# Dealing one queue's later loads over the sequences of an attention stage, and sharing its first issues between two queues

### What is the reference?

```python
q = jnp.einsum('bte,hde->bhtd', xs, wq)
k = jnp.einsum('bte,hde->bhtd', xs, wk)
v = jnp.einsum('bte,hde->bhtd', xs, wv)
wei = jnp.einsum('bhtd,bhsd->bhts', q, k) * scale
wei = jax.nn.softmax(jnp.where(causal, wei, -jnp.inf), axis=-1)
out = jnp.einsum('bhts,bhsd->bhtd', wei, v)
...
x = _layernorm(x + _L0_attn_ref(x, L0_attn_Wq, L0_attn_Wk, L0_attn_Wv), axis=-1)
x = _layernorm(x + _L0_ffn_ref(x, L0_ffn_router_w, L0_ffn_router_b, L0_ffn_expert_w, L0_ffn_expert_b), axis=-1)
x = _layernorm(x + _L1_attn_ref(x, L1_attn_W, L1_attn_b), axis=-1)
x = _layernorm(x + _L1_ffn_ref(x, ...), axis=-1)
```

### Which lines change?

SyncE's stream is reordered. The loads of x for sequences 4 to 7 and the twelve later loads no longer stand in one block before the pieces of sequence 2. x of sequence 4 goes out before those pieces; then each turn of the loop over the sequences issues maxima, rows and pieces as before, and after them one x load and the loads that `turns` names. The expert bias has a semaphore of its own, and GpSimd's `bias_parts` stands two sequences later. For sequence 0 the work is divided: SyncE issues q's pieces and rows, and ScalarE issues k's pieces and rows. The semaphore of the rows is split in two, one for k and even q heads and one for odd q heads, and TensorE waits for the second only at its second chunk.

```diff
-            for a in range(2):
-                spread_run(b, a, runs[a])
+            for a in range(2 if b > 0 else 1):
+                spread_run(sp, b, a, runs[a])
...
-                for a in range(2):
+                for a in (1, 0) if b > 0 else (0,):
                     for par in range(2):
...
-                        sp.dma_start(dst, pieces_d[b % 2, a, 0:SPREAD[a], par]).then_inc(qk_rows[b % 2], 16)
+                        rows_of(sp, b, a, par)
...
             load_x(3)
             write_pieces(1)
             read_rows(1)
-            for b in range(4, NB):
-                load_x(b)
+            load_x(4)
+            write_pieces(2)
...
-            for dst, src in later:
-                sp.dma_start(dst, src, allow_slow_non_contiguous=True).then_inc(ld_later, 16)
-            write_pieces(2)
+            turns = ((1,), (0,), (2, 3), (4, 5, 6, 7, 8), (9,), (10,), (11,), ())
             for b in range(NB):
                 sp.wait_ge(nmT_sb, b + 1)
                 sp.dma_start(qT[KS:KM, b % KB, 0, :, :], nmT[0:24, :]).then_inc(nm_rows[0], 16)
                 if b + 2 < NB:
                     read_rows(b + 2)
                 if b + 3 < NB:
                     write_pieces(b + 3)
+                if b + 5 < NB:
+                    load_x(b + 5)
+                for i in turns[b]:
+                    sp.dma_start(*later[i], allow_slow_non_contiguous=True).then_inc(ld_e0b if i == 1 else ld_later, 16)
...
             def bias_parts():
-                pool.wait_ge(ld_later, 16 * N_LATER)
+                pool.wait_ge(ld_e0b, 16)
...
-                if s == 2:
+                if s == 4:
                     bias_parts()
...
+            def first_runs():
+                act.wait_ge(part_mid, 1)
+                spread_run(act, 0, 1, 2)
+                act.wait_ge(part_low, 1)
+                spread_run(act, 0, 1, 0)
+
+            def first_rows():
+                act.wait_ge(spread, 96)
+                act.wait_ge(k_ones, 2)
+                for par in range(2):
+                    rows_of(act, 0, 1, par)
...
+                        if s == -2:
+                            act.wait_ge(part_hi, 1)
+                            spread_run(act, 0, 1, 1)
+                        if s == -1:
+                            first_rows()
...
-                if k == 0:
-                    pe.wait_ge(qk_rows[b % 2], 64 * (b // 2 + 1))
+                if k < 2:
+                    pe.wait_ge(qk_rows[k][b % 2], (48, 16)[k] * (b // 2 + 1))
```

More of the change, by code:

```diff
@@ L191, in attention @@
         spread, zeros, k_ones = sem("spread"), sem("zeros"), sem("k_ones")
-        qk_rows = [sem(f"qk_rows{i}") for i in range(2)]
+        qk_rows = [[sem(f"{name}_rows{i}") for i in range(2)] for name in ("k_and_even_q", "odd_q")]
         a_ps, a_max = sem("a_ps"), sem("a_max")
@@ L203, in attention @@
         dve_c, act_c, pool_c = sem("dve_c"), sem("act_c"), sem("pool_c")
-        ld_later, masks = sem("ld_later"), sem("masks")
+        ld_later, ld_e0b, masks = sem("ld_later"), sem("ld_e0b"), sem("masks")
         tables, bias_ok = sem("tables"), sem("bias_ok")
@@ L238, in chunk, with spread_run, rows_of @@
             return u, c, c % 2, [4 * u + j for j in js]
+        def spread_run(eng, b, a, j):
+            (lo, hi), row = RUNS[a][j], sum(h - l for l, h in RUNS[a][:j])
+            eng.dma_start(pieces_d[b % 2, a, row:row + hi - lo].rearrange("i c d (r t) -> (c d r) i t", t=T),
+                          piece[:, b % 2, lo:hi, a, :]).then_inc(spread, 16)
+        def rows_of(eng, b, a, par):
+            rows = slice(64 * par, 64 * par + SPREAD[a] * HD)
+            dst = qT[rows, b % KB, par, :, :] if a == 0 else kT[rows, b % KB, :, :]
+            eng.dma_start(dst, pieces_d[b % 2, a, 0:SPREAD[a], par]).then_inc(qk_rows[1 if a == 0 and par == 1 else 0][b % 2], 16)
         block = ctx.enter_context(nc.Block())
@@ L249, in load_x @@
                              x_in[b].rearrange("(n p) c -> p n c", p=P)).then_inc(ld_x[b], 16)
[L251 to L255, removed]
             def write_pieces(b):
-                at_least(sp, qk_rows[b % 2], 64 * (b // 2))
+                for par in range(2):
+                    at_least(sp, qk_rows[par][b % 2], (48, 16)[par] * (b // 2))
                 for ready, runs in ((part_hi, (2, 1)), (part_mid, (0, 2)), (part_low, (1, 0))):
                     sp.wait_ge(ready, b + 1)
-                    for a in range(2):
-                        spread_run(b, a, runs[a])
+                    for a in range(2 if b > 0 else 1):
+                        spread_run(sp, b, a, runs[a])
             def read_rows(b):
@@ L272, in read_rows @@
                     sp.wait_ge(b_ps, 12 * (b - KB + 1))
-                for a in range(2):
+                for a in (1, 0) if b > 0 else (0,):
                     for par in range(2):
-                        rows = slice(64 * par, 64 * par + SPREAD[a] * HD)
-                        dst = qT[rows, b % KB, par, :, :] if a == 0 else kT[rows, b % KB, :, :]
-                        sp.dma_start(dst, pieces_d[b % 2, a, 0:SPREAD[a], par]).then_inc(qk_rows[b % 2], 16)
+                        rows_of(sp, b, a, par)
             load_x(1)
@@ L313, in _ @@
                     write_pieces(b + 3)
-            sp.wait_ge(ld_later, 16 * N_LATER)
+                if b + 5 < NB:
+                    load_x(b + 5)
+                for i in turns[b]:
+                    sp.dma_start(*later[i], allow_slow_non_contiguous=True).then_inc(ld_e0b if i == 1 else ld_later, 16)
+            sp.wait_ge(ld_later, 16 * (N_LATER - 1))
         N_LDW = 16 * 3
@@ L525, in _ @@
                         inT_out(s + 3)
+                        if s == -2:
+                            first_runs()
                     b, kb = (s - 2, k + 12 - LAG) if k < LAG else (s - 1, k - LAG)
```

### Where does the old version spend its time?

How to read it: one execution, slowest core, us unless ns; L and a number is a source line. 1 busy time by engine, 2 the same in 40 slices (tenths; PEclk the granted TensorE clock), 3 DMA queues, 4 the chain that set the end, 5 groups by cost and what they waited for, 6 DMA issues and landing times.

```text
span 447.1 us, 7807 instructions
## 1 busy us (share of the span) xinstructions
PE 367.8 (82%) x2682; PEld 290.2 (65%) x2697; DVE 294.3 (66%) x837; ACT 200.0 (45%) x434; POOL 200.0 (45%) x305
## 2 busy tenths in 40 slices
PE   5564089899988879766579898999999999999991
PEld 2343056667666555444358776988888888988881
DVE  4156067878886662488899788478548886476543
ACT  2101056667656557466425634244525336333331
POOL 8710042523434333457623325445345666545652
PEclk9879589999999898998979998899999999999997
DMA  4559954244132000000000021112013114112401
GB/s 113 166 151 238 315 150 121 61 122 144 49 111 79 4 3 1 2 0 3 0 1 1 1 51 69 48 24 73 23 48 95 62 36 104 38 36 85 115 4 48
DMA packets 30262, 31.26 MB, mean 70 GB/s; under 512 B 3568, under 2 KB 23408, under 8 KB 30224
## 3 DMA queue, kind: packets, MB, share of 16 engines
q1 hardware_dynamic: 29304, 30.53, 23.7%
q10 hardware_dynamic: 920, 0.25, 0.3%
HBM read 21.99 MB, written 8.59 MB: 68 GB/s over the span
## 4 chain that ended last, share of the span: by engine, by line
PE 41%; DVE 10%; POOL 2%; issue 2%; ACT 1%; ACTq 0%; POOLq 0%; DVEq 0%
PE mm L1673 25%; PE dn L1673 11%; DVE above L1382 3%; PE tr L1673 2%; DVE bst L1436 1%; PE tr L1708 1%; DVE x L1456 1%; DVE thr L1393 1%; POOL act_lo L1237 1%; PE mm L1637 1%; POOL rstd L1208 1%; PE tr L1699 1%; PE tr L1649 1%; DVE met L1390 1%; PE tr L1666 0%
## 5 line engine op out<-in xcount | busy, mean ns | idle before, releaser
L589 DVE TENSOR_REDUCE mx<-abank 128x2 f32<-128x512 f32 (+1 forms) x96 | 64.6, 685 | 48.8 <-PE abank L733 48.4
L387 POOL TENSOR_SCALAR_AFFINE_SELECT probs<-probs 128x1024 f32<-128x1024 f32 x32 | 35.0, 1094 | 87.7 <-ACT probs L473 87.7
L473 ACT ACTIVATE probs<-bbank 128x512 f32<-128x512 f32 x96 | 55.2, 603 | 40.3 <-PE bbank L747 38.3
L1237 POOL TENSOR_TENSOR act_lo<-act_in,act_hi 128x256 fp32r<-128x256 f32 x72 | 53.1, 759 | 26.9 <-ACT act_hi L1348 26.2
L1673 PE MATMUL mm<-hT_hi,w_hi 128*128 128x512 f32 x144 | 58.8, 408 | 0.3 <-DVE half L1580 0.3
L1673 PE MATMUL mm<-hT_lo,w_hi 128*128 128x512 f32 x144 | 57.1, 396 | 0.0
L1673 PE MATMUL mm<-hT_hi,w_lo 128*128 128x512 f32 x144 | 57.0, 396 | 0.0
L747 PE MATMUL bbank<-qT,kT 128*128 128x128 bf16 (+1 forms) x256 | 37.7, 255 | 21.4 <-DMA qT<-nmT 21.3
L1243 POOL TENSOR_TENSOR act_in<-half,uw 128x256 f32<-128x256 f32 x32 | 31.0, 970 | 52.2 <-DVE uw L1596 52.2
L1580 DVE SCALAR_TENSOR_TENSOR half<-half,mm 128x512 f32<-128x512 f32 x36 | 24.7, 685 | 36.6 <-ACT half L1353 36.4
L1348 ACT CAST act_hi<-act_in 128x256 fp32r<-128x256 f32 x72 | 27.6, 405 | 40.8 <-DVE act_in L1599 33.4
(11 more groups left out here) (247 smaller groups left out, 827.1 us busy)
## 6 DMA issues: line engine op xcount, KB each, us to landing
wb<-shares SPq DMA_DIRECT2D x32, 256.0 KB, 3.4
qT<-pieces SPq DMA_DIRECT2D x16, 224.0 KB
pieces<-piece SPq DMA_DIRECT2D x16, 192.0 KB, 4.9
kT<-pieces SPq DMA_DIRECT2D x16, 192.0 KB
x<-in_L_attn_x SPq DMA_DIRECT2D x8, 256.0 KB, 7.2
pieces<-piece SPq DMA_DIRECT2D x16, 128.0 KB, 4.1
out<-x SPq DMA_DIRECT2D x8, 256.0 KB, 2.9
pieces<-piece SPq DMA_DIRECT2D x16, 64.0 KB, 2.8
```

What stands on the lines that cost most here:

```text
L387: pool.affine_select(out=part, in_=part, compare_op=ALU.is_ge, fill=0.0, base=0, pattern=[[0, 8], [1, P]], channel_multiplier=-1).then_inc ...
L473: act.activation(probs[:, u, k % 6, :], bbank[n % 3][:, :], ACT.Exp, scale=SCALE).then_inc(b_exp, 1)
L589: dve.tensor_reduce(mx[:, t, par, pairs[0]:pairs[-1] + 1], abank[n % 2][:, :].rearrange("p (h s) -> p h s", h=len(pairs)), AX.X, ALU.max). ...
L1237: pool.tensor_tensor(act_lo[:, j % 2, at].bitcast(F32R), act_in[:, j % 2, at], act_hi[:, j % 2, at], ALU.subtract).then_inc(lo_ok, 1)
```

### What were the times without the change?

| what | value |
|---|---|
| median of three runs | 450.31 us (448.28 to 451.79) |
| the profiled execution | 449.12 us, span 447.1 us |
| TensorE busy | 367.8 us (82%) |
| TensorE busy between 38 and 56 us | 2.69 us of 18 |
| granted TensorE clock in that stretch | 0.71 |
| DMA engines busy in that stretch | 0.98, at 280 GB/s |
| TensorE busy between 88 and 104 us | 14.53 us of 16 |
| DMA engines busy between 88 and 104 us | 0.35, at 103 GB/s |

### What happened to the run time?

The edit saved 3.8% of the run time.

The changed kernel took 432.69 us, the median of four runs (429.8 to 436.16), against 451.05 us for the kernel before (four runs, 448.28 to 455.43). The ratio is 0.9616, with a 95% interval of 0.9512 to 0.972; it leaves out the one slow run, the 455.43 us of the kernel before. The profiled execution of the changed kernel took 433.8 us with a span of 431.9 us.

What follows compares the result with a forecast made beforehand. The prediction took TensorE as the bound from about 57 us on, with the attention stage still filling before. Gains of 15.0, 1.0, 1.5 and 0.8 us less a 1.5 us cost made 16.8 us: 433.5 us, range 430 to 440.

Steps and rivals of the forecast that it cites:

- The large term: TensorE's wait for sequence 0's negated maxima at 56.57 us falls from 15.88 to about 0.9 us, a gain of 15.0 us.
- The clock term: Matmuls at 56.57 us, behind the long idle stretch, would no longer run at the lower clock: about 0.8 us gained.
- The term for the second wait: TensorE's DMA wait of 1.58 us at 37.25 us: with less queued, perhaps 1.0 us of it goes.
- The term for the first sequence: TensorE's 5.75 us wait at 24.02 us: issuing sequence 0's rows on two queues saves an estimated 1.5 us.
- The cost of dealing: Dealt loads share the DMA engines with pieces and maxima in seven sequences: a loss of 1.5 us in all.
- The danger to the other side: Dealt loads delay each of seven following maxima by 3 us, 21 us against 18.3 of gains: 453 us; slower given 0.02.

### Why was the prediction right?

The time was forecast as 433.5 us (430 to 440) and came out as 432.69. The main cause, as forecast, is SyncE's issue order: SyncE no longer issues the loads for the later layers ahead of transfers that TensorE waits for. Before, TensorE stood 15.88 us for the negated maxima of sequence 0; after, 0.64 us. With the loads dealt over the sequences and the rest of the change undone, the kernel took 433.44 us (ratio 0.9636, 0.9594 to 0.9677). With the loads in their old block, but sequence 0's transfers divided between SyncE and ScalarE and the rows' order and semaphore new, it took 448.48 us (0.9982, 0.9946 to 1.0017).

**The large term was right.** The prediction expected 15.0 us of the wait for sequence 0's maxima to go, worked out from the time at which ScalarE had the maxima ready (38.93 us) and the time that the transfer takes in a running sequence (2.55 us). From the transposition of the maxima to the matmul that uses them the change saved 18.34 - 3.07 = 15.27 us.

**Its reason was told too narrowly.** The prediction counted the delayed maxima alone. When, in the kernel before, only the transfer of the even heads' maxima of sequence 0 was given to ScalarE, the wait for it fell to 2.77 us, and yet the kernel took 453.25 us (ratio 1.0057, 1.0031 to 1.0083): TensorE stood 14.34 us later on, for the rows of sequence 2, whose pieces also stood behind the loads. The change gains because it takes the loads out from in front of both. The trace of the kernel before already had this second limit: the rows of sequence 2 landed at 65.85 us, less than 1 us before TensorE used them. The run with the moved transfer also shows that the nearly saturated DMA engines (0.98 from 38 to 56 us in the kernel before) were not what held the maxima back: from a second queue they were there 4.5 us after their issue began, while the engines stood at 1.00. The Trainium skill, DMA: Bandwidth & Descriptors, section "Queues, rings and completion order", says that a DMA engine takes turns between the queues that have work for it, packet by packet. The traces fit this: that transfer of 12 KB took 4.5 us on ScalarE's queue with the loads waiting on SyncE's, and 6.2 us on SyncE's queue right behind the large weight loads when all twelve stood in one block behind sequence 0's maxima.

**The clock term was right.** It was put at 0.8 us for the matmuls right behind the long wait, at 0.61 us, that would take 0.40. Up to sequence 1's maxima the stage took 10.16 us instead of 10.90, 0.74 us. That is a net figure: from the first to the fifth group of matmuls of the second pass it took 2.62 us instead of 3.74, and 0.4 us of that gain went into a longer wait for VectorE behind them (0.95 against 0.56). Before, the granted clock was 0.71 in the stretch with the idle time; after, it was 1.00 from 38 to 54 us, the level of 2.4 GHz.

**The term for the second wait was too small, and its reason half wrong.** Of the 1.58 us that TensorE waited for sequence 1's rows, the prediction expected 1.0 us to go, from less traffic on the queue. All of it went. But with the loads dealt alone 1.19 us remained, so less traffic alone gave 0.4 us. With the rest of the change and the loads in their old block, 1.72 us of waiting was left, at the second chunk of scores: it takes both. What in the rest of the change did its share is open. The split of the semaphore hardly did, since with the whole change even the odd heads' rows had landed at 35.40 us, 0.1 us after the first chunk started without a wait; all rows of the sequence were there 5.7 us after the end of their last issue, against 7.0 us with the loads dealt alone.

**The term for the first sequence was wrong.** For sequence 0 the estimate was a start 1.5 us sooner, because its last rows would be issued sooner on two queues. They were (16.63 us against 17.88), and the first scores still began at 24.10 us against 24.02. Issue was not the limit: with nothing else sent behind them until they had landed, the rows still needed 8.87 us from first issue to first scores, against 9.64 with the change and 9.37 before. The Trainium skill, DMA: Bandwidth & Descriptors, section "Issuing engines are not separate DMA queues", says that starting DMAs from several engines saves only the time of issuing, as all run on the same 16 DMA engines. The trace agrees: 1.25 us less until the last issue, and nothing at the landing of the rows that the first scores need (24.05 us against 23.98).

**The cost of dealing was put too high.** The prediction charged 1.5 us over seven sequences for the dealt loads' share of the DMA engines. The lead over the kernel before was 17.59 us at sequence 1's maxima and 17.40 us at sequence 6's, so it was 0.2 us, and that also holds the expert bias's split, which moved into these sequences. The waits for the maxima of sequences 1 to 6 are 0.15 to 0.70 us, as before (0.38 to 0.64), and that of sequence 7 is 2.2 us in both. The errors of 1.5 us in the first sequence and 1.3 us here have opposite signs and nearly cancel: it is luck that the sum is closer than its terms.

**The danger to the other side was real, but not in this form.** It was that each load would delay the next maxima. With all twelve loads in one block behind sequence 0's maxima it happens at once: TensorE waits 13.82 us for the maxima of sequence 1, and the kernel takes 447.48 us (0.9961, 0.9925 to 0.9996). In the change as made, no turn's loads hold SyncE until the next maxima: behind the turn with the most loads, five, the last issue ends at 94.56 us, and the next maxima go out at 99.10.

### What carries over to other kernels?

An engine that issues both bulk loads and small transfers on the critical path serves them in program order, so look at what stands in front of each small transfer, and at everything behind the bulk, before counting on one move. Loads that are needed late should be dealt into the gaps of a steady loop: putting them one step later in one block only moved the wait to the next sequence (447.48 us against 432.69). A second queue helps a small transfer past a backlog, but does not shorten a group of transfers whose own landing, and not its issue, is what the consumer waits for.

### What did the runs show of the hardware?

Issuing itself became slow when many loads stood in one block. The twelve loads held SyncE for 15.5 us in one block before and 15.0 us in one block later on, but dealt over seven sequences their issues sum to 8.7 us. The bias load of 2 KB, a piece of that, took 3.05 us to issue in the block and 0.50 us when dealt, and the last weight matrix 3.30 us against 0.72. It is not the bias load as such: in the later block it took 0.51 us, and there the last two loads took most, 3.00 and 3.42 us. What the issue waits for inside the block no record shows.

The rows of sequence 0, 832 KB in four transfers, took nearly 9 us from first issue to first scores with nothing sent behind them, at shares of 0.42, 0.40 and 0.19, so they used less than half of the 16 engines' time. The Trainium skill, DMA: Bandwidth & Descriptors, section "Why a DMA increments its semaphore by 16 and not by 1", says that such a DMA runs on the largest number of engines up to 16 that divides the slowest dimension of both sides. As an estimate by that rule the rows of q run on 7 engines (7 pieces on the DRAM side) and those of k on 6; a share of 0.40 is 6.4 engines of 16. The trace of the changed kernel agrees: the semaphore of sequence 0's odd q rows is incremented once at 16.73 us, right behind their issue, and seven times as they land (20.76 to 23.49 us), while a transfer of pieces makes 16 increments. What another shape of the rows would gain, no run here shows.
